# Two Mamba layers: delta and delta*u made chunk by chunk, a first batch on eight banks, grouped weight loads, and half of the expert norms inside layer 2

## The chip, the cores and the metric

One core of a Trainium2 chip runs the kernel. The metric is the time of one execution on the device in microseconds (us). A profiled execution comes with it: the hardware profiler wrote down when each instruction of the five engines ran. TensorE is PE in its rows (PEld is its weight load), VectorE is DVE, ScalarE is ACT, GpSimd is POOL, and SyncE, which here only issues transfers (DMAs), is SP.

## The reference

The input x is 8 batches x 512 positions x 256 features, float32. Four blocks follow each other, each with a residual and a layer norm without weights:

```python
x = _layernorm(x + _L0_attn_ref(x, ...), axis=-1)   # Mamba, 512 inner channels, 16 states, rank of dt 16
x = _layernorm(x + _L0_ffn_ref(x, ...), axis=-1)    # 8 experts, each token goes to the best one
x = _layernorm(x + _L1_attn_ref(x, ...), axis=-1)   # Mamba again, rank of dt 1
x = _layernorm(x + _L1_ffn_ref(x, ...), axis=-1)    # 256 -> 1024, butterflies, gelu, butterflies, -> 256
```

A Mamba block is, for every batch:

```python
x, z = split(hidden @ in_proj_w.T)
u = silu(causal_conv4(x) + conv_b)                       # per channel, 4 taps
dt_low, Bv, Cv = split(u @ x_proj_w.T)
delta = softplus(dt_low @ dt_proj_w + dt_proj_b)         # 512 channels x 512 positions
h[t] = exp(delta[t] * A) * h[t-1] + delta[t]*u[t]*Bv[t]  # 512 channels x 16 states
y[t] = sum_n h[t, n] * Cv[t, n] + u[t] * D
out = (y * silu(z)) @ out_proj_w.T
```

## The kernel before

**Batches, chunks and steps.** Each Mamba layer goes over its 8 batches (B = 8). The 512 channels are 4 chunks of 128 (C = 4). The recurrence puts 32 channels x 4 states on the 128 partitions, and one step treats 32 channels x 8 states as 128 partitions x 1024 elements; a batch has 32 steps (`STEPS`), 8 for each chunk. g counts batches over both layers, t counts steps.

**One step** is: ACT writes exp(delta*A) into a PSUM pair `ring` (`decays`); POOL multiplies `du_rep` (delta*u) by the B rows into one of six buffers `dbu` (`input_terms`, L532); DVE scans along time (L1236); the product of the state with the C rows is made by DVE (`read_out`, L1246), in every fourth step by POOL (L544, five steps behind its own queue); PE sums the states (`state_sum`). ACT can be two steps ahead of DVE (two ring halves) and POOL six (six `dbu` buffers): the term of step s waits until scan s-6 is done.

**The way of delta.** One batch ahead, ACT makes the softplus as ln(1 + exp(-|v|)) + relu(v): Abs and Relu from PSUM (L704, L705), Exp (L710) and Ln (L714), the last two over all four chunks at once. POOL then adds the two halves (`delta`, L514) and multiplies by u (`du`, L517) chunk by chunk. SP stores each chunk to DRAM (`store_chunk`, L325) and reads it back with each channel's row in all 4 places it is needed (`spread_chunk`, L336, 8 DMAs of 256 KB), into one of two halves of `delta_rep`/`du_rep`. The B and C rows take a similar way (`xdbl`, `rows_bc`, L309 and L318).

**Order.** Nothing schedules this at run time: every engine has its queue written out. Tables say behind which step of the running batch an engine does a piece for the next one: `PE_AT`, `ACT_AT`, `DVE_AT`, `POOL_AT`. So at step 25 of a batch POOL makes all eight chunk operations of the next batch. SP's queue per batch is: rows B (first half), four chunk stores, spread of chunk 0, the other rows, spreads of chunks 1 to 3.

```python
POOL_AT = dict(delta=25, norm=31)
if b < B - 1 and s == POOL_AT["delta"]:
    input_chunks(g + 1)
```

**Start of a layer.** The first batch has no batch before it to hide behind. All weights count on one semaphore (`w_loaded`), for which PE, ACT, POOL and DVE wait. The projections and convolutions of the four chunks go through the two PSUM banks of `pj`, two chunks at a time; one Silu over all chunks follows, then the small projections, then softplus and the eight POOL operations, and only then the store and the spread.

**Between the layers** stands the expert block. Its rows are scattered to `x_sorted` (zeroed first by one DMA of 5888 KB) and the results gathered back by indirect DMAs of POOL (`gather`, L611, four for each of 8 row groups, called experts e in the code). DVE adds them to x (L1424), takes statistics and applies the norm; POOL makes the power -1/2 (`norm_power`). All 8 of these stand before layer 2's first batch; POOL's `taps` (the diagonal weights of the convolution, L553) come behind them. (The code counts the layers 0 and 1; the text says layer 1 and layer 2.)

## Time and profile before

| | |
|---|---|
| median of three runs | 2864.92 us (2863.96 to 2866.54) |
| profiled execution, its own time | 2863.11 us |
| its span, first to last instruction | 2861.3 us |
| busy: PE, DVE, ACT, POOL | 65%, 65%, 46%, 66% of the span |
| layer 1, first scan to the last batch's first scan | 88.05 to 945.67 us |
| layer 2, first scan to the last batch's first scan | 1638.13 to 2495.61 us |

How to read it: a row of the timeline has the start and the length in us, the engine, the line of the code, the operation, what it writes and reads, how often it ran in a row, and in brackets the idle time before it and what ended that. A row of the waits says which engine waited on which, how long in total, how often and at most. Shares of busy time are means over stages with different limits; what a stage is worth is read inside it.

### The profile page before, as it was taken

To read this page: it belongs to the slowest core of one execution; us is meant where nothing else is said; L and a number is where in the kernel's file an instruction comes from. 1 tells how busy PE (TensorE), PEld (TensorE's weight loads), DVE (VectorE), ACT (ScalarE), POOL (GpSimd) and SP (SyncE) were. 2 spreads that over 40 slices of the span, in tenths; PEclk is the share of its full clock that TensorE was granted. 3 is DMA by queue.
4 is the path that set the end of the run, shared out by engine and by line. 5 is a ranking of instruction groups with operands and counts; after the bars stand their busy time and mean duration, and the time that the engine had idled before them with its cause. 6 is when DMAs were issued, how large, how long until landed. Compare 5 with 4: busy or idle time off the path is not lost. (4 is left out here: it accounts for less than half of the span.)

```text
span 2861.3 us, 27821 instructions
## 1 busy us (share of the span) xinstructions
PE 1853.8 (65%) x8664; PEld 891.1 (31%) x8664; DVE 1855.6 (65%) x1471; ACT 1312.5 (46%) x2428; POOL 1889.6 (66%) x1026
## 2 busy tenths in 40 slices
PE   5537466574856454799992474665757557456998
PEld 2102121211212134688881121211212112113665
DVE  0779889888988974000035097897888888894222
ACT  3556465655746530222230374646657465552221
POOL 1879888897898953881006288897978989792000
PEclk8768687786877675899996786877878778667999
DMA  5634526354362605686642435163443626241100
GB/s 194 151 83 97 131 47 147 93 116 103 75 147 52 155 31 182 223 298 206 194 127 92 105 74 139 39 158 94 103 113 65 147 67 141 83 95 55 42 32 22
DMA packets 196862, 323.30 MB, mean 113 GB/s; under 512 B 32497, under 2 KB 84081, under 8 KB 194434
## 3 DMA queue, kind: packets, MB, share of 16 engines
q1 hardware_dynamic: 190498, 294.52, 39.4%
q0 software_dynamic: 6240, 27.27, 2.6%
q8 instruction: 60, 0.98, 0.1%
q14 instruction: 64, 0.52, 0.1%
HBM read 256.18 MB, written 57.15 MB: 110 GB/s over the span
## 5 line engine op out<-in xcount | busy, mean ns | idle before, releaser
L532 POOL TENSOR_TENSOR dbu<-du_rep,rows_bc 128x1024 f32<-128x1024 f32 x512 | 1189.7, 2354 | 127.2 <-DMA du_rep<-chunk_scratch 107.2
L1236 DVE TENSOR_TENSOR_SCAN ring<-ring,dbu 128x1024 f32<-128x1024 f32 x384 | 877.1, 2284 | 221.1 <-ACT ring L737 157.0
L737 ACT ACTIVATE ring<-delta_rep,a_neg 128x512 f32<-128x512 f32 (+1 forms) x1024 | 658.6, 675 | 1.0 <-issue 0.2
L1002 PE MATMUL y<-prod,stack 128*32 128x512 f32 x2048 | 365.0, 848 | 432.9 <-POOL prod L544 414.6
L1246 DVE TENSOR_TENSOR prod<-ring,rows_bc 128x1024 f32<-128x1024 f32 x384 | 470.2, 1224 | 13.2
L735 ACT ACTIVATE ring<-zero_col 128x1 f32<-128x1 f32 x512 | 86.8, 170 | 678.8 <-DVE prod L1246 429.6
L1236 DVE TENSOR_TENSOR_SCAN dbu<-ring,dbu 128x1024 f32<-128x1024 f32 x128 | 292.1, 2282 | 156.2 <-POOL dbu L532 91.3
L544 POOL TENSOR_TENSOR prod<-dbu,rows_bc 128x1024 f32<-128x1024 f32 x128 | 300.8, 2350 | 12.8 <-DVE dbu L1236 12.8
L1002 PEld LDWEIGHTS y<-prod,stack 128*32 128x32 f32 x2048 | 72.8, 142 | 716.1 <-issue 679.7
L998 PE MATMUL y<-u,skip 32*32 32x512 f32 x512 | 114.0, 974 | 243.8 <-DVE prod L1246 141.7
L938 PE MATMUL pj<-xs,taps 32*32 32x512 f32 (+3 forms) x2048 | 230.4, 593 | 38.3 <-POOL taps L553 38.3
L514 POOL TENSOR_TENSOR delta<-delta,du 128x512 f32<-128x512 f32 x64 | 80.9, 1264 | 247.3 <-ACT du L714 247.3
L1397 DVE TENSOR_TENSOR yt<-pj,b 128x512 f32<-128x512 f32 x23 | 15.9, 692 | 328.9 <-PE pj L1129 328.9
L964 PE MATMUL pj<-xT,w_in 128*128 128x512 f32 x256 | 133.7, 669 | 66.9 <-ACT yz L719 64.1
L501 POOL TENSOR_SCALAR ve<-mv 128x4 f32<-128x4 f32 x32 | 7.3, 228 | 254.6 <-DVE mv L1272 253.4
L611 POOL DMA_INDIRECT yg<-y_sorted,dest x32 | 32.6, 1018 | 215.9 <-DMA y_sorted<-yt 207.1
L1129 PE MATMUL pj<-w,hid 128*128 128x256 f32 x736 | 162.7, 379 | 0.0
L1129 PEld LDWEIGHTS pj<-w,hid 128*128 128x128 f32 x736 | 138.1, 190 | 17.9
L954 PE MATMUL pj<-xd_row,w_dt 16*128 16x512 f32 (+1 forms) x128 | 92.4, 857 | 75.0 <-ACT delta L705 62.1
L927 PE MATMUL pj<-xT,w_in 128*128 128x512 f32 x256 | 123.3, 626 | 1.4 <-ACT xT L675 1.4
L938 PEld LDWEIGHTS pj<-xs,taps 32*32 32x32 f32 x2048 | 59.6, 105 | 206.9 <-issue 167.7
L1475 DVE TENSOR_TENSOR x<-x,pj 128x512 f32 x16 | 11.0, 688 | 165.6 <-PE pj L1208 165.6
(154 smaller groups left out, 2453.6 us busy)
## 6 DMA issues: line engine op xcount, KB each, us to landing
delta_rep<-chunk_scratch SPq DMA_DIRECT2D x256, 256.0 KB, 4.8
du_rep<-chunk_scratch SPq DMA_DIRECT2D x256, 256.0 KB, 7.6
w<-in_W SPq DMA_DIRECT2D x46, 1024.0 KB, 5.7
rows_bc<-xdbl_scratch SPq DMA_DIRECT2D x256, 128.0 KB, 7.5
chunk_scratch<-delta SPq DMA_DIRECT2D x64, 256.0 KB, 3.1
chunk_scratch<-du SPq DMA_DIRECT2D x64, 256.0 KB, 3.2
bf_w<-in_up_w POOLq DMA_DIRECT2D x7, 1024.0 KB, 7.5
bf_w<-in_down_w POOLq DMA_DIRECT2D x7, 1024.0 KB, 8.0
```

The source lines that it names most:

```text
L532: nc.gpsimd.tensor_tensor(out=dbu[:, t % DBU, :, :], in0=du_rep[:, c % 2, i:i + 1, :].broadcast_to([P, 2, L]), in1=rows_bc[:, 0, 2 * j:2 * ...
L544: nc.gpsimd.tensor_tensor(out=prod[:, t % PRODS, :, :], in0=dbu[:, t % DBU, :, :], in1=rows_bc[:, 1, 2 * j:2 * j + 2, :], op=ALU.mult).the ...
L737: a = nc.scalar.activation(ring[:, s % 2, i, i:L], delta_rep[:, c % 2, q, i:L], ACT.Exp, scale=a_neg[:, c, q, 2 * j + i:2 * j + i + 1])
L927: i = nc.tensor.matmul(pj[:, c % 2, :], w_in[:, k, c * P:(c + 1) * P], xT[:, k, :], start=(k == 0), stop=(k == K - 1))
L938: i = nc.tensor.matmul(pj[rows, c % 2, k:L], taps[rows, c, PAD - k, :], xs[rows, c % 2, 0:L - k], start=(k == 0), stop=(k == PAD), tile_po ...
L954: nc.tensor.matmul(pj[:, (c + 1) % 2, :], w_dt[low, c * P:(c + 1) * P], xd_row[low, :], start=True, stop=True).then_inc(dt_ps, 1)
L964: i = nc.tensor.matmul(pj[:, c % 2, :], w_in[:, k, DI + c * P:DI + (c + 1) * P], xT[:, k, :], start=(k == 0), stop=(k == K - 1))
L998: nc.tensor.matmul(y[rows, c % 2, :], skip[rows, c, :], half(u, g)[rows, c, :], start=True, stop=False, tile_position=(DL * q, DL * q))
L1002: m = nc.tensor.matmul(y[DL * q:DL * (q + 1), c % 2, :], stack[:, :], prod[:, (Q * n + q) % PRODS, i, :], start=False, stop=(j == PAIRS - ...
L1129: m = nc.tensor.matmul(banks[6 + s][:, r * D:(r + 1) * D], hid[:, f, r * P:(r + 1) * P], w2[:, s, f, :], start=(f == 0), stop=(f == FB - 1))
L1236: nc.vector.tensor_tensor_scan(out=term if by_pool(t) else decay, data0=decay, data1=term, initial=0.0, op0=ALU.mult, op1=ALU.add).then_in ...
L1246: nc.vector.tensor_tensor(out=prod[:, s % PRODS, :, :], in0=ring[:, s % 2, :, :], in1=rows_bc[:, 1, 2 * j:2 * j + 2, :], op=ALU.mult).then ...
```

## The change

1. POOL's eight chunk operations are no longer one piece. Chunk 0 of the next batch is made before step 28; chunks 1, 2 and 3 are made in the batch that uses them, before its steps 1, 8 and 15. SP stores chunk c just before it spreads it.
2. The first batch of a layer uses all eight PSUM banks: four projections go to `ring`, four convolutions to `pj` and `y`, each Silu comes straight from PSUM with its bias, the four dt products have a bank each, Ln goes chunk by chunk, and DVE instead of POOL makes the first batch's eight chunk operations.
3. Weights count on three semaphores: `w_in_loaded`, `chan_loaded` (convolution weights, biases, D) and `w_loaded` (the rest). The zeroing of `x_sorted` moves in SP's queue behind the spreads of layer 1's first batch.
4. Of the eight expert row groups only four (`EARLY`) are finished before layer 2; the others are gathered (step 5), added and measured (DVE, step 15), powered (POOL, step 21) and normalised (ACT, step 24) in layer 2's batches 0 to 3. `yg` has one buffer instead of two, and `taps` of layer 2 are made before the gathers.

```diff
+        w_in_loaded, chan_loaded = sem("w_in_loaded"), sem("chan_loaded")
...
-        DVE_AT = dict(gate=(18, 20, 27, 3), res=(23, 25), stats=26)
-        POOL_AT = dict(delta=25, norm=31)
+        DVE_AT = dict(gate=(18, 20, 27, 3), res=(23, 25), stats=26, expert=15)
+        POOL_AT = dict(delta=(28, 1, 8, 15), norm=31, gather=5, expert=21)
+        ACT_AT["expert"] = 24
+        EARLY = 4
+
+        NORMS = [("mamba", 0, b) for b in range(B)] + [("expert", 0, b) for b in range(EARLY)]
+        for b in range(B):
+            NORMS += [("expert", 0, b + EARLY)] if b + EARLY < B else []
+            NORMS += [("mamba", 1, b - 1)] if b else []
+        NORMS += [("mamba", 1, B - 1)]
...
+        def first_dt(c):
+            return (ring[:, 0, 1, :], ring[:, 1, 0, :], ring[:, 1, 1, :], y[:, 0, :])[c]
...
+                sp.dma_start(w_in[:, :, :], hbm[p + "w_in"].rearrange("(k p) e -> p k e", p=P)).then_inc(w_in_loaded, 16)
...
+                    sp.dma_start(dst, src).then_inc(chan_loaded, 16)
...
                 spread_state_rows(g, 0, 0)
-                for c in range(C):
-                    store_chunk(g, c)
+                store_chunk(g, 0)
                 spread_chunk(g, 0)
...
                 for c in range(1, C):
+                    store_chunk(g, c)
                     spread_chunk(g, c)
...
+                    if b == 0 and lay == 0:
+                        sp.wait_ge(zero_made, 1)
+                        sp.dma_start(x_sorted.rearrange("(n p) d -> p n d", p=P),
+                                     zero_row[:, :, :].broadcast_to([P, TILES * TR, D])).then_inc(sorted_zeroed, 16)
...
-            def input_chunks(g):
+            def input_chunk(g, c):
 
                 pool.wait_ge(ln_ready, g + 1)
                 pool.wait_ge(u_ready, g + 1)
-                for c in range(C):
-                    nc.gpsimd.tensor_tensor(out=delta[:, c, :], in0=delta[:, c, :], in1=du[:, c, :],
-                                            op=ALU.add).then_inc(delta_ready, 1)
-                    pool.wait_ge(delta_ready, C * g + c + 1)
-                    nc.gpsimd.tensor_tensor(out=du[:, c, :], in0=delta[:, c, :], in1=half(u, g)[:, c, :],
-                                            op=ALU.mult).then_inc(du_ready, 1)
+                nc.gpsimd.tensor_tensor(out=delta[:, c, :], in0=delta[:, c, :], in1=du[:, c, :],
+                                        op=ALU.add).then_inc(delta_ready, 1)
+                pool.wait_ge(delta_ready, C * g + c + 1)
+                nc.gpsimd.tensor_tensor(out=du[:, c, :], in0=delta[:, c, :], in1=half(u, g)[:, c, :],
+                                        op=ALU.mult).then_inc(du_ready, 1)
+
+            def make_taps(lay):
+                pool.wait_ge(stack_made, Q - 1)
+                pool.wait_ge(chan_loaded, 64 * (lay + 1))
+                ge(pool, conv_ps, C * B * lay)
...
-                input_chunks(lay * B)
+                if lay == 0:
+                    make_taps(0)
                 for b in range(B):
                     g = b + lay * B
                     for s in range(STEPS):
-                        if b < B - 1 and s == POOL_AT["delta"]:
-                            input_chunks(g + 1)
+                        for c in range(C):
+                            if s == POOL_AT["delta"][c]:
+                                if c == 0:
+                                    if b < B - 1:
+                                        input_chunk(g + 1, 0)
+                                elif b:
+                                    input_chunk(g, c)
                         input_terms(g, s)
...
+                        if lay and b + EARLY < B:
+                            if s == POOL_AT["gather"]:
+                                gather(b + EARLY)
+                            if s == POOL_AT["expert"]:
+                                norm_power(norm_no("expert", 0, b + EARLY), True)
...
-                gather(0)
-                gather(1)
-                for e in range(B):
-                    norm_power(B + e)
-                    if e + 2 < B:
-                        pool.wait_ge(gathered_added, e + 1)
-                        gather(e + 2)
+                make_taps(1)
+                for e in range(EARLY):
+                    gather(e)
+                    norm_power(norm_no("expert", 0, e))
             def gather(e):
 
+                ge(pool, gathered_added, e)
                 for i in range(TT):
                     t = e * TT + i
                     nc.gpsimd.indirect_dma_start(
-                        out=yg[:, e % 2, i, :], out_offset=None,
+                        out=yg[:, i, :], out_offset=None,
                         in_=y_sorted, in_offset=bass.IndirectOffsetOnAxis(ap=dest[:, t:t + 1], axis=0)
-                        ).then_inc(gathered[e % 2], 16)
+                        ).then_inc(gathered, 16)
...
+            def first_xs(g, c):
+
+                act.wait_ge(xin_ps, C * g + c + 1)
+                nc.scalar.activation(half(u, g + 1)[:, c, :], ring[:, c // 2, c % 2, :], ACT.Copy).then_inc(xin_sb, 1)
+
+            def first_u(g, c):
+
+                act.wait_ge(conv_ps, C * g + c + 1)
+                bank = pj[:, c % 2, :] if c < 2 else y[:, c % 2, :]
+                nc.scalar.activation(half(u, g)[:, c, :], bank, ACT.Silu, bias=chan[:, 0, c:c + 1]).then_inc(conv_sb, 1)
+
+            def first_delta(g, lay, R):
+
+                act.wait_ge(xdbl_ps, g + 1)
+                nc.scalar.activation(xd_row[0:2 * N + R, :], ring[0:2 * N + R, 0, 0, :], ACT.Copy).then_inc(xdbl_sb, 1)
+                for c in range(C):
+                    act.wait_ge(dt_ps, C * g + c + 1)
+                    bank = first_dt(c)
+                    nc.scalar.activation(du[:, c, :], bank, ACT.Abs, bias=chan[:, 1, c:c + 1])
+                    nc.scalar.activation(delta[:, c, :], bank, ACT.Relu, bias=chan[:, 1, c:c + 1]).then_inc(dt_sb, 1)
+                delta_exp(g)
+                act.wait_ge(sp_exp, g + 1)
+                for c in range(C):
+                    nc.scalar.activation(du[:, c, :], du[:, c, :], ACT.Ln,
+                                         bias=1.0).then_inc(ln_first if c < C - 1 else ln_ready, 1)
...
-                for c in range(0, C, 2):
-                    take_x(g, c)
-                    take_x(g, c + 1)
-                    take_conv(g, c)
-                    take_conv(g, c + 1)
-                pre_u(g)
-                pre_xdbl(g, R)
                 for c in range(C):
-                    take_dt(g, c)
-                delta_exp(g)
-                delta_ln(g)
+                    first_xs(g, c)
+                for c in range(C):
+                    first_u(g, c)
+                act.wait_ge(conv_sb, C * (g + 1))
+                act.sem_inc(u_ready, 1)
+                act.wait_ge(w_loaded, 16 * W_DMAS * (lay + 1))
+                ge(act, a_ready, lay)
+                nc.scalar.activation(a_neg[:, :, :, :], a_log[:, :, :, :], ACT.Exp).then_inc(a_exp, 1)
+                first_delta(g, lay, R)
...
+                        if lay and s == ACT_AT["expert"] and b + EARLY < B:
+                            normalise(b + EARLY, norm_no("expert", 0, b + EARLY))
...
+            def first_X(g, c):
+                pe.wait_ge(xT_sb, K * (g + 1))
+                for k in range(K):
+                    i = nc.tensor.matmul(ring[:, c // 2, c % 2, :], w_in[:, k, c * P:(c + 1) * P], xT[:, k, :],
+                                         start=(k == 0), stop=(k == K - 1))
+                i.then_inc(xin_ps, 1)
+
+            def first_conv(g, c):
+                pe.wait_ge(taps_made, g // B + 1)
+                pe.wait_ge(xin_sb, C * g + c + 1)
+                bank = pj if c < 2 else y
+                for k in range(DCONV):
+                    for q in range(Q):
+                        rows = slice(DL * q, DL * (q + 1))
+                        i = nc.tensor.matmul(bank[rows, c % 2, k:L], taps[rows, c, PAD - k, :],
+                                             half(u, g + 1)[rows, c, 0:L - k],
+                                             start=(k == 0), stop=(k == PAD), tile_position=(DL * q, DL * q))
+                i.then_inc(conv_ps, 1)
+
+            def first_rows(g, R):
+                low = slice(2 * N, 2 * N + R)
+                for c in range(C):
+                    pe.wait_ge(conv_sb, C * g + c + 1)
+                    i = nc.tensor.matmul(ring[0:2 * N + R, 0, 0, :], w_x[:, c, 0:2 * N + R], half(u, g)[:, c, :],
+                                         start=(c == 0), stop=(c == C - 1))
+                i.then_inc(xdbl_ps, 1)
+                pe.wait_ge(xdbl_sb, g + 1)
+                for c in range(C):
+                    nc.tensor.matmul(first_dt(c), w_dt[low, c * P:(c + 1) * P], xd_row[low, :],
+                                     start=True, stop=True).then_inc(dt_ps, 1)
...
+                pe.wait_ge(w_in_loaded, 16 * (lay + 1))
                 for c in range(C):
-                    pre_dt(g, R, c)
+                    first_X(g, c)
+                for c in range(C):
+                    first_conv(g, c)
+                pe.wait_ge(w_loaded, 16 * W_DMAS * (lay + 1))
+                first_rows(g, R)
...
-                    norm_experts(0, 1)
-                if lay:
-                    norm_experts(1, B // 2 - 1)
-                    norm_expert(B - 1, 0, 0)
+                    for e in range(1, EARLY):
+                        add_expert(e)
+                        norm_stats(e, norm_no("expert", 0, e))
+                        norm_apply(e, norm_no("expert", 0, e))
+                for c in range(C):
+                    if c < C - 1:
+                        dve.wait_ge(ln_first, (C - 1) * lay + c + 1)
+                    else:
+                        dve.wait_ge(ln_ready, g + 1)
+                    nc.vector.tensor_tensor(out=delta[:, c, :], in0=delta[:, c, :], in1=du[:, c, :],
+                                            op=ALU.add).then_inc(delta_ready, 1)
+                    dve.wait_ge(delta_ready, C * g + c + 1)
+                    dve.wait_ge(u_ready, g + 1)
+                    nc.vector.tensor_tensor(out=du[:, c, :], in0=delta[:, c, :], in1=half(u, g)[:, c, :],
+                                            op=ALU.mult).then_inc(du_ready, 1)
...
+                        if lay and s == DVE_AT["expert"] and b + EARLY < B:
+                            add_expert(b + EARLY)
+                            dve.wait_ge(norm_done, norm_no("expert", 0, b + EARLY))
+                            norm_stats(b + EARLY, norm_no("expert", 0, b + EARLY))
```

POOL's queue where a batch ends and the next begins. Before (L532 is a step's term, L544 a read-out, L514 and L517 make a chunk, L501 begins the norm's power), four chunks stand between the terms of steps 24 and 25:

```order
L532 TENSOR_TENSOR dbu<-du_rep,rows_bc 128x1024 x2
L514 TENSOR_TENSOR delta<-delta,du 128x512
L517 TENSOR_TENSOR du<-delta,u 128x512
...
L532 TENSOR_TENSOR dbu<-du_rep,rows_bc 128x1024 x2
L544 TENSOR_TENSOR prod<-dbu,rows_bc 128x1024
L532 TENSOR_TENSOR dbu<-du_rep,rows_bc 128x1024 x4
L544 TENSOR_TENSOR prod<-dbu,rows_bc 128x1024
L532 TENSOR_TENSOR dbu<-du_rep,rows_bc 128x1024
L501 TENSOR_SCALAR ve<-mv 128x4
```

The pair L514/L517 stands four times there (the rows left out are the other three). Now, from the term of step 27 to the next batch's step 7 (L562 is the term, L574 the read-out, L533 and L536 a chunk, L521 to L526 the norm's power):

```order
L562 TENSOR_TENSOR dbu<-du_rep,rows_bc 128x1024
L533 TENSOR_TENSOR delta<-delta,du 128x512
L536 TENSOR_TENSOR du<-delta,u 128x512
L562 TENSOR_TENSOR dbu<-du_rep,rows_bc 128x1024 x3
...
L562 TENSOR_TENSOR dbu<-du_rep,rows_bc 128x1024
L533 TENSOR_TENSOR delta<-delta,du 128x512
L536 TENSOR_TENSOR du<-delta,u 128x512
L562 TENSOR_TENSOR dbu<-du_rep,rows_bc 128x1024 x2
L574 TENSOR_TENSOR prod<-dbu,rows_bc 128x1024
L562 TENSOR_TENSOR dbu<-du_rep,rows_bc 128x1024 x4
```

One chunk stands behind step 27, the next behind step 0 of the batch that uses it.

SP's queue for one batch, with what each issue waits for. Before:

```order
L318 DMA rows_bc<-xdbl_scratch 32x2x512 [waits dbu_made,bc_stored]
L325 DMA chunk_scratch<-delta 128x512 [waits du_ready]
L325 DMA chunk_scratch<-du 128x512
...
L336 DMA delta_rep<-chunk_scratch 32x4x512 [waits dbu_made,dA_ready,dd_stored0]
L336 DMA du_rep<-chunk_scratch 32x4x512 x4
L318 DMA rows_bc<-xdbl_scratch 32x2x512 [waits dbu_made]
```

All four stores (three are left out) stand ahead of the spread of chunk 0. Now, from that spread to the spread of chunk 1:

```order
L355 DMA delta_rep<-chunk_scratch 32x4x512 [waits dbu_made,dA_ready,dd_stored0]
L355 DMA du_rep<-chunk_scratch 32x4x512 x4
L337 DMA rows_bc<-xdbl_scratch 32x2x512 [waits dbu_made]
L337 DMA rows_bc<-xdbl_scratch 32x2x512 [waits pool_prod,prod_made]
L344 DMA chunk_scratch<-delta 128x512 [waits du_ready]
L344 DMA chunk_scratch<-du 128x512
L355 DMA delta_rep<-chunk_scratch 32x4x512 [waits dbu_made,dA_ready,dd_stored1]
```

The store of chunk 1 now stands behind the row loads, and its spread must wait for that store's landing. (Rows that only continue an issue are left out.)

## Rows read from the trace of the kernel before

**Rows 1.** The waits, whole span: total us, times, longest us.

```profile
DVE ring L1236 <- ACT ring L737: 157.0, 22, 75.0
...
DVE dbu L1236 <- POOL dbu L532: 91.3, 14, 6.5
...
DVE ring L1236 <- POOL dbu L532: 64.0, 30, 5.7
```

**Rows 2.** Timeline of DVE in a middle batch of layer 2 and into the next.

```profile
2187.57 2.29 DVE L1236 TENSOR_TENSOR_SCAN dbu<-ring,dbu 128x1024 f32<-128x1024 f32 x1 [4.19 <-ACT ring L737]
...
2193.23 0.68 DVE L1253 TENSOR_TENSOR yz<-y,yz 128x512 f32<-128x512 f32 x1
...
2211.54 2.30 DVE L1236 TENSOR_TENSOR_SCAN ring<-ring,dbu 128x1024 f32<-128x1024 f32 x1 [0.41 <-ACT ring L737]
...
2221.63 2.29 DVE L1236 TENSOR_TENSOR_SCAN dbu<-ring,dbu 128x1024 f32<-128x1024 f32 x1 [6.53 <-POOL dbu L532]
...
2250.43 2.30 DVE L1236 TENSOR_TENSOR_SCAN ring<-ring,dbu 128x1024 f32<-128x1024 f32 x1 [4.13 <-POOL dbu L532]
```

**Rows 3.** Busy time by window, layer 1's last batch: us, PE, PEld, DVE, ACT, POOL.

```profile
945.67:1052.60 106.93, 43.52 (x200) 13.46 (x200) 105.36 (x70) 50.35 (x102) 94.33 (x44) 0.66 0.29 66
```

**Rows 4.** Timeline of POOL in the batch of rows 2.

```profile
2158.93 9.29 POOL L532 TENSOR_TENSOR dbu<-du_rep,rows_bc 128x1024 f32<-128x1024 f32 x4
...
2170.67 9.30 POOL L532 TENSOR_TENSOR dbu<-du_rep,rows_bc 128x1024 f32<-128x1024 f32 x4
...
2208.92 1.27 POOL L514 TENSOR_TENSOR delta<-delta,du 128x512 f32<-128x512 f32 x1 [10.09 <-ACT du L714]
...
2247.99 6.94 POOL L532 TENSOR_TENSOR dbu<-du_rep,rows_bc 128x1024 f32<-128x1024 f32 x3 [5.59 <-DMA du_rep<-chunk_scratch]
```

**Rows 5.** Timeline of SP's issues at the same place.

```profile
2235.54 2.13 SPq L336 DMA_DIRECT2D delta_rep<-chunk_scratch  x4
```

**Rows 6.** DMA issues of the page: count, KB each, median us from issue to landing.

```profile
chunk_scratch<-delta SPq DMA_DIRECT2D x64, 256.0 KB, 3.1
...
x_sorted<-zero_row SPq DMA_DIRECT2D x1, 5888.0 KB, 29.2
```

**Rows 7.** Timeline of PE, ACT, POOL and DVE before layer 1's first scan.

```profile
11.93 1.94 PE L918 MATMUL pj<-ident,x 128*128 128x128 f32 x8 [11.93 <-DMA a_log<-in_L_A_log]
14.56 6.04 PE L927 MATMUL pj<-xT,w_in 128*128 128x512 f32 x8 [0.69 <-ACT xT L675]
...
42.22 5.33 PE L945 MATMUL pj<-u,w_x 128*48 128x512 f32 x8 [4.03 <-ACT u L693]
...
55.87 1.28 ACT L710 ACT_TABLE_LOAD   x1
...
60.38 1.91 ACT L714 ACTIVATE du<-du 128x2048 f32<-128x2048 f32 x1
...
62.37 1.26 POOL L514 TENSOR_TENSOR delta<-delta,du 128x512 f32<-128x512 f32 x1 [49.34 <-ACT du L714]
...
85.29 16.18 POOL L532 TENSOR_TENSOR dbu<-du_rep,rows_bc 128x1024 f32<-128x1024 f32 x7 [12.64 <-DMA du_rep<-chunk_scratch]
...
88.05 2.30 DVE L1236 TENSOR_TENSOR_SCAN ring<-ring,dbu 128x1024 f32<-128x1024 f32 x1 [74.97 <-ACT ring L737]
```

**Rows 8.** Timeline of POOL, DVE and PE before layer 2's first scan.

```profile
1511.16 0.95 POOL L611 DMA_INDIRECT yg<-y_sorted,dest  x1 [0.30 <-issue]
...
1514.47 1.72 DVE L1424 SCALAR_TENSOR_TENSOR x<-yg,w_top,x 128x256 f32<-128x256 f32 x4 [9.59 <-DMA yg<-y_sorted,dest]
...
1518.14 0.24 POOL L501 TENSOR_SCALAR ve<-mv 128x4 f32<-128x4 f32 x1 [0.98 <-DVE mv L1272]
...
1522.06 1.94 PE L918 MATMUL pj<-ident,x 128*128 128x128 f32 x8 [16.16 <-issue]
...
1568.33 9.03 PE L938 MATMUL pj<-xs,taps 32*32 32x512 f32 x64 [38.31 <-POOL taps L553]
...
1638.13 2.30 DVE L1236 TENSOR_TENSOR_SCAN ring<-ring,dbu 128x1024 f32<-128x1024 f32 x1 [68.73 <-ACT ring L737]
```

90 lines of the change are left out of this document (35 added, 55 removed).

## The prediction

> **What bounds the kernel now.** I read the waits first, then the timelines of the engines through one change of batch, then the two starts of a layer. In the 14 places where one batch follows another inside a layer, VectorE is the engine that sets the pace, and it stands still for GpSimd: 91.3 us ahead of scans into `dbu` and 64.0 us ahead of scans into `ring`, 155.3 us in all [rows 1]. The timeline shows two stops per change of batch. The first (6.53 us, at 2221.63) is the eight chunk operations: GpSimd stood 10.09 us until ScalarE's Ln was done at 2208.9, then made eight operations of some 1.28 us, 10.3 us in all, while the six-deep lead in `dbu` ran out [rows 2, 4]. The second (4.13 us, at 2250.43) is the spread of chunk 0 of the new batch: SP issues it from 2235.54, behind four stores, and it is usable at 2247.99, 12.4 us later [rows 2, 4, 5]. A third stop has nothing to do with GpSimd: 4.19 us at 2187.57 behind ScalarE's Silu block, and 0.41 us behind its Ln [rows 2]. The starts of the layers come next: no scan before 88.05 us in layer 1, and 116.1 us from the first transposition (1522.06) to the first scan (1638.13) in layer 2 [rows 7, 8].
>
> **Middle batches.** Nothing is removed from the work; the eight operations move. The last batch of a layer has no successor and shows what VectorE needs without GpSimd's stops: 106.9 us, with one short wait for ScalarE of about half a us in it [rows 3]. With the Silu stop (4.19 less that half) and the Ln stop, a middle batch needs 106.9 + 3.7 + 0.4 = 111.0 us. Now GpSimd: from 2158.93 to 2170.67 four terms and one read-out take 11.74 us, so eight such groups are 93.9 us, the chunks 10.3 us, the norm's power about 2 us, together 106.2 us [rows 4]. It is 4.8 us below VectorE, but has idle places of its own, so I follow the data through:
>
> Chunk 0 stands behind the term of step 27, which is free once scan 21 is done; Ln ends at about that time, so the 10.09 us of standing shrink to some tenths. Chunk 0 would be made by 2211.5. Its store is issued at once (0.9 us), lands 3.1 us later [rows 6], and the spread takes 12.4 us [rows 4, 5]: usable near 2228. GpSimd in the meantime makes the terms of steps 28 to 31, a read-out and the power (five operations of 2.35 us and 2 us, to 2225.3), and waits some 2.5 us. VectorE, not stopped, would begin the new batch 28 us behind scan 24 at 2211.54, near 2239.6. The term is there at 2230.4, so the second stop is gone, too. Chunk 1 is made behind step 0, but SP can store it only when the read-out of step 29 has freed the C rows (2240) and they are issued (2242): store, landing and spread end near 2258.3, GpSimd asks at 2257.1, VectorE at 2265.5. Chunks 2 and 3 have over 12 us to spare. By step 15, with three chunks made, GpSimd's lead over VectorE has fallen to about 1 us; the Silu stop and the second half of the batch, which has one chunk only, build it up again. So I take both stops as gone: 155.3 less 14 short ones of 0.23 us gives 152 us. The margin is thin, and the range says so: if each of the 12 batches with three own chunks keeps 2 us, 128 us.
>
> **Layer 1's start** [rows 7]. Transpositions began at 11.93, when the last weight (a_log) was in; the projections at 14.56. With w_in alone awaited I let them begin at 9: 5.5 us (between 0, if w_in lands last, and 6.5). The projection and convolution products stay; the pass of Silu over all chunks goes, 4.0 us that TensorE stood at 42.22. The small products overlap with the last convolution and no longer wait for Relu: 3 us, an estimate between 0 and 5. The Exp table load (1.28 at 55.87) hides behind TensorE; Ln hands over a quarter, 1.91 less 0.7 = 1.2 us. The spread began 11.2 us after Ln (73.5, worked back from 85.29 by about 12): now two VectorE operations of about 0.7 us (the row at 2193.23 in rows 2 is one of that size), 0.9 us of issue and 3.1 us of landing, 5.5 us: 5.7 us. Sum 20.7, I take 21 us (12 to 26). The zeroing DMA, 29.2 us long [rows 6], is now issued near step 16 of the first batch; the next load that anyone waits for is that of chunk 0 behind step 27, over 35 us later: nothing, at the worst 5 us.
>
> **Layer 2's start** [rows 8]. Transposition to scan is 116.1 us here and 76.1 us in layer 1 (88.05 less 11.93); the 40.0 us between them are TensorE's wait for `taps`, which stood behind all eight gathers. They are made ahead of the gathers now, so 40.0 goes, and of layer 1's gain all but the weights' 5.5: 15.2. I take 55 us. What stands behind it: four expert groups one after another, since `yg` has one buffer: four gathers (1.25 us each with the gap), landing 3.3 us after the last issue (1511.16 to 1514.47), add and statistics 3.7 us (to 1518.14), power 1.3 us: about 12.4 us a group. The fourth is normalised near 1559; VectorE is needed for the first chunk near 1562. Were a group 2 us longer, 3 us come back.
>
> **Expert work inside layer 2.** VectorE gets 3.6 us in batches 0 to 3 at step 15. ScalarE's Silu block, for which VectorE stops 4.19 us at step 17, does not depend on it [rows 2], so it is covered; uncovered it costs 14 us. GpSimd gets four gathers and a power, 5.0 + 2.0 us. Batch 0 makes no chunks 1 to 3 and carries it. Batches 1 to 3 would need 106.2 + 7.0 + 2.5 = 115.7 against 111.0, and enter with little lead: 4.7 a batch, plus about 6 to rebuild the lead. I take 20 us (0 to 34).
>
> **Sum.** 152 + 21 + 55 - 20 = 208 us off the profiled execution's 2863.1: 2655. The median of the runs stood 1.8 us above that execution, so I say 2657 us.
>
> A rule that speaks against the gathers' new place: they took 0.95 us each beside VectorE's norm work [rows 8]. The Trainium skill, page "SBUF — State Buffer", section on the two separate sides, says that GpSimd cannot write the descriptors of its own DMAs while VectorE runs an operation that takes both ports. By that rule, if scans counted as such, each gather would wait; if they do not, nothing changes. No row shows a gather beside a scan.
>
> **Rivals.**
> A. GpSimd becomes the bound in middle batches, because a spread of 2 MB arrives later or it keeps less lead than I think. For it: 106.2 us of work plus 2.5 and 1.2 us of waits is 109.9 against 111.0. Against it: spread 0 now follows one store, not four. At 4 us in each of 12 batches, 48 us: 2705.
> B. Gathers are held up by VectorE: 16 in the loop, each behind one scan of 2.29 us [rows 2], 37 us: 2694.
> C. More is won: the gathers' batches lose nothing, and both starts reach their upper ends (5 and 8 us more): 2657 - 33 = 2624.
> D. Slower. The place is SP's queue: chunk 1's store stands behind row loads that wait for GpSimd's read-out of step 29, and the spread waits for the store. If that round trip, 16 us in my sum, is not hidden, VectorE stops before step 8 in every batch. It decides from 208/12 = 17.3 us a batch; with the 7 us of cover at step 8 (2265.5 less 2258.3) the trip would have to take 40 us. At 43 us: 2900.
> E. The chunks' new places change nothing since GpSimd waits for Ln anyway: only the starts win, 2865 - 76 = 2789. Against it: Ln stood at 2208.9 and step 28's term is wanted by VectorE 18 us later.
>
> **How the numbers follow.** My forecast 0.62 (its own range 2636 to 2685); A 0.17, B 0.05, C 0.10, D 0.03, E 0.03. The range 2624 to 2708 holds all but E, D and the tails of A and C. A difference of 0.2% (5.7 us) is what a measurement can tell. Only D is slower, and a small part of it lands near no change: faster 0.96, same 0.01, slower 0.03.
>
> **What would show it.** The middle batches run at about 111 us from first scan to first scan (116 in layer 2's batches 1 to 3); VectorE's waits for GpSimd fall from 155 to under 35 us, while the stops for ScalarE stay near 4.2; GpSimd's 10.09 us before the chunk is under 1 and its wait for the spread about 2.5. The first scan is at about 67 us, and in layer 2 about 61 us behind the first transposition. I am wrong if VectorE still stops before step 0, if it stops before steps 8 to 15 outside the gather batches, or if a start moves by less than half of what I say.

## The result

| | before | changed |
|---|---|---|
| median of 4 runs, us | 2864.44 (2861.25 to 2866.54) | 2651.38 (2649.07 to 2653.23) |
| profiled execution, us | 2863.11 | 2649.07 |
| its span, us | 2861.3 | 2647.3 |

The ratio of the changed kernel to the one before is 0.9257 (95% interval 0.9241 to 0.9273). The forecast was 2657 us in a range of 2624 to 2708. The total came out 6 us from it, but three of its terms were off by 16 us and more, not all to one side, so the closeness of the total is luck.

The page of the changed kernel, busy time and three of the rows of 40 slices:

```profile
PE 1841.1 (70%) x8664; PEld 895.7 (34%) x8664; DVE 1886.6 (71%) x1471; ACT 1314.2 (50%) x2446; POOL 1875.2 (71%) x1018
...
DVE  0999999999999924000032699999999999993222
...
POOL 0999999999999906880002689999999999980000
PEclk8868878788787665999997678787888878769999
```

VectorE has a 9 in every slice that lies wholly inside a layer. What its scans wait for, as the waits of its lines put it (first the engine and line, then total us, times, longest; the last line is from the view of one line's waits, total us and times):

```profile
DVE ring L1319 <- ACT ring L792: 33.2, 17, 13.0
...
DVE dbu L1319 <- ACT ring L792: 32.4, 13, 3.0
...
  POOL dbu L562: 1.6, 2
```

GpSimd's part fell from 155.3 us [rows 1] to 1.6, and ScalarE's from 221.9 (157.0 and 64.9) to 65.6. ScalarE's sums hold the idle time ahead of each layer's first scan, which belongs to the starts (75.0 and 68.7 us before, 13.0 and 12.6 now); behind the first scans it is 78.3 us before and 40.1 now. Then the two stops of one batch of layer 1, and two windows from one scan of step 24 to the next (length in us, busy us of PE, PEld, DVE, ACT, POOL, then TensorE's granted clock, the busy share of the DMA engines and GB/s):

```profile
449.62 2.29 DVE L1319 TENSOR_TENSOR_SCAN dbu<-ring,dbu 128x1024 f32<-128x1024 f32 x1 [3.00 <-ACT ring L792]
473.63 2.30 DVE L1319 TENSOR_TENSOR_SCAN ring<-ring,dbu 128x1024 f32<-128x1024 f32 x1 [0.44 <-ACT ring L792]
```
```profile
473.63:583.08 109.45, 75.97 (x378) 25.26 (x376) 105.19 (x71) 71.49 (x133) 104.63 (x54) 0.81 0.46 114
1810.53:1928.55 118.02, 79.88 (x384) 26.28 (x386) 116.69 (x83) 73.19 (x136) 110.91 (x62) 0.81 0.44 112
```

The stops of 6.53 and 4.13 us [rows 2] are gone, and the Silu stop is 3.00 where it was 4.19. The second window is a batch of layer 2 with an expert group in it: 8.6 us longer. VectorE's busy time grew most (105.19 to 116.69), GpSimd's from 104.63 to 110.91.

Cut at the first and last scan of each layer, the execution shows where the 214 us are:

| stretch | before | changed | gain | forecast |
|---|---|---|---|---|
| to layer 1's first scan | 88.05 | 66.55 | 21.5 | 21 |
| layer 1, first to last scan | 961.0 | 866.4 | 94.6 | 76 |
| from there to layer 2's first scan | 589.1 | 551.3 | 37.8 | 55 |
| layer 2, first to last scan | 960.8 | 903.6 | 57.2 | 56 (76 less 20) |
| the rest | 262.4 | 259.4 | 3.0 | 0 |

Two places of the changed kernel explain why the last two terms missed (the start of layer 2 and the expert work). VectorE in front of layer 2's first scan, and ScalarE's Exp that it waits for:

```profile
1405.55 1.46 DVE L1362 TENSOR_SCALAR x<-x,mv,rstd 128x256 f32<-128x256 f32 x4 [1.50 <-POOL rstd L522]
1435.86 0.19 DVE L1369 TENSOR_SCALAR a_neg<-a_neg 128x64 f32<-128x64 f32 x1 [28.85 <-ACT a_neg L824]
1435.97 1.67 DVE L1523 SCALAR_TENSOR_TENSOR x<-yg,w_top,x 128x256 f32<-128x256 f32 x4
...
1466.21 0.68 DVE L1380 TENSOR_TENSOR delta<-delta,du 128x512 f32<-128x512 f32 x1
...
1484.24 2.30 DVE L1319 TENSOR_TENSOR_SCAN ring<-ring,dbu 128x1024 f32<-128x1024 f32 x1 [12.64 <-ACT ring L792]
```
```profile
1433.36 0.69 ACT L715 ACTIVATE u<-y,chan 128x512 f32<-128x512 f32 x1 [2.74 <-PE y L990]
...
1435.50 0.26 ACT L824 ACTIVATE a_neg<-a_log 128x64 f32<-128x64 f32 x1
```

And VectorE and GpSimd inside batch 0 of layer 2, where an expert group is added:

```profile
1537.91 10.20 DVE L1523 SCALAR_TENSOR_TENSOR x<-yg,w_top,x 128x256 f32<-128x256 f32 x4
...
1540.47 7.36 POOL L562 TENSOR_TENSOR dbu<-du_rep,rows_bc 128x1024 f32<-128x1024 f32 x3
```

The four additions take 1.67 us at 1435.97, where GpSimd stands, and 10.20 us at 1537.91, where it multiplies.

### The profile page after: what moved, and what is told of

The parts are those of the page before. It is cut to its first block and busy times, and to the rows that moved or that the text cites. A ratio compares the mean times of both kernels' runs of the same rounds, so it can differ in the third digit from the quotient of the medians.

```text
span 2647.3 us, 27814 instructions
## 1 busy us (share of the span) xinstructions
PE 1841.1 (70%) x8664; PEld 895.7 (34%) x8664; DVE 1886.6 (71%) x1471; ACT 1314.2 (50%) x2446; POOL 1875.2 (71%) x1018
## 5 line engine op out<-in xcount | busy, mean ns | idle before, releaser
L562 POOL TENSOR_TENSOR dbu<-du_rep,rows_bc 128x1024 f32<-128x1024 f32 x512 | 1193.3, 2358 | 117.5 <-DMA du_rep<-chunk_scratch 86.2
L1087 PE MATMUL y<-prod,stack 128*32 128x512 f32 x2048 | 344.9, 806 | 185.5 <-DVE prod L1329 98.8
L574 POOL TENSOR_TENSOR prod<-dbu,rows_bc 128x1024 f32<-128x1024 f32 x128 | 301.7, 2357 | 28.6 <-DVE dbu L1319 28.6
L1083 PE MATMUL y<-u,skip 32*32 32x512 f32 x512 | 100.5, 867 | 284.7 <-DVE prod L1329 260.0
L1087 PEld LDWEIGHTS y<-prod,stack 128*32 128x32 f32 x2048 | 67.0, 134 | 441.5 <-issue 268.2
L521 POOL TENSOR_SCALAR ve<-mv 128x4 f32<-128x4 f32 x32 | 7.3, 227 | 292.8 <-DVE mv L1355 291.6
L1049 PE MATMUL pj<-xT,w_in 128*128 128x512 f32 x256 | 147.6, 729 | 91.6 <-ACT yz L774 87.1
L1023 PE MATMUL pj<-xs,taps 32*32 32x509 f32 (+3 forms) x1792 | 200.3, 589 | 6.7 <-ACT xs L736 6.6
L544 POOL TENSOR_TENSOR taps<-stack,conv_w 128x512 f32<-128x512 f32 x2 | 2.1, 1046 | 216.3 <-DMA y_sorted<-yt 209.9
L1039 PE MATMUL pj<-xd_row,w_dt 16*128 16x512 f32 (+1 forms) x112 | 87.0, 917 | 80.2 <-ACT delta L760 51.5
L1012 PE MATMUL pj<-xT,w_in 128*128 128x512 f32 x224 | 115.0, 661 | 29.0 <-ACT xT L704 29.0
L1083 PEld LDWEIGHTS y<-u,skip 32*32 32x32 f32 x512 | 11.7, 122 | 344.8 <-DVE prod L1329 294.4
L1049 PEld LDWEIGHTS pj<-xT,w_in 128*128 128x128 f32 x256 | 57.4, 236 | 199.2 <-ACT yz L774 112.5
```

Source lines behind the costliest of these rows:

```text
L562: nc.gpsimd.tensor_tensor(out=dbu[:, t % DBU, :, :], in0=du_rep[:, c % 2, i:i + 1, :].broadcast_to([P, 2, L]), in1=rows_bc[:, 0, 2 * j:2 * ...
L574: nc.gpsimd.tensor_tensor(out=prod[:, t % PRODS, :, :], in0=dbu[:, t % DBU, :, :], in1=rows_bc[:, 1, 2 * j:2 * j + 2, :], op=ALU.mult).the ...
L1012: i = nc.tensor.matmul(pj[:, c % 2, :], w_in[:, k, c * P:(c + 1) * P], xT[:, k, :], start=(k == 0), stop=(k == K - 1))
L1023: i = nc.tensor.matmul(pj[rows, c % 2, k:L], taps[rows, c, PAD - k, :], xs[rows, c % 2, 0:L - k], start=(k == 0), stop=(k == PAD), tile_po ...
L1049: i = nc.tensor.matmul(pj[:, c % 2, :], w_in[:, k, DI + c * P:DI + (c + 1) * P], xT[:, k, :], start=(k == 0), stop=(k == K - 1))
L1083: nc.tensor.matmul(y[rows, c % 2, :], skip[rows, c, :], half(u, g)[rows, c, :], start=True, stop=False, tile_position=(DL * q, DL * q))
```

## Experiments

All start from the changed kernel unless they say otherwise; times are medians of 4 runs (1 or 5 where said).

**1. What held the expert groups back at layer 2's start.** `a_neg`'s sign change moved behind them:

```diff
-                dve.wait_ge(a_exp, lay + 1)
-                nc.vector.tensor_scalar(a_neg[:, :, :, :], a_neg[:, :, :, :], -1.0, None, ALU.mult)...
                 if lay:
                     for e in range(1, EARLY):
                         add_expert(e)
                         ...
+                dve.wait_ge(a_exp, lay + 1)
+                nc.vector.tensor_scalar(a_neg[:, :, :, :], a_neg[:, :, :, :], -1.0, None, ALU.mult)...
```

> The changed kernel with one instruction moved: the VectorE product that turns the sign of a_neg (0.19 us) now stands behind the expert groups 1 to 3 in VectorE's queue, not ahead of them. Theory: it waits for ScalarE's Exp of a_log, which now comes behind the four Silus, so it held the three groups back by 28.85 us; without it the groups follow group 0 at 12.0 us each from 1407 and are done near 1443, before the first Ln (1448.9), so the first scan of layer 2 comes near 1467 instead of 1484.2, and the kernel takes 2651 - 17 = 2634 us (2631 to 2638). Rival: the groups are held by the one gather buffer and POOL's work, and the first scan by the spread of chunk 0; then the move gives under 4 us, 2647 to 2651.

Measured: 2635.69 us, 15.7 below. VectorE's timeline:

```profile
1414.53 1.67 DVE L1523 SCALAR_TENSOR_TENSOR x<-yg,w_top,x 128x256 f32<-128x256 f32 x4 [5.51 <-DMA yg<-y_sorted,dest]
...
1449.23 0.69 DVE L1380 TENSOR_TENSOR delta<-delta,du 128x512 f32<-128x512 f32 x1 [3.79 <-ACT du L729]
...
1467.31 2.30 DVE L1319 TENSOR_TENSOR_SCAN ring<-ring,dbu 128x1024 f32<-128x1024 f32 x1 [12.68 <-ACT ring L792]
```

Group 1 is added at 1414.53 instead of 1435.97, and the first chunk waits for ScalarE's Ln, no longer for the groups. The place of one instruction of 0.19 us in a queue cost 16 us.

**2. All groups ahead of the layer** (`EARLY = 8`).

> The changed kernel with all eight expert groups ahead of the first scan of layer 2 (EARLY = 8), none inside its batches. Theory: the four batches that held a group take 109.5 us again instead of 115 to 118, 32 us less in all, since VectorE's four additions no longer wait for POOL's products; the four more groups of 12.0 us each put the first scan of layer 2 back by 48 us, to 1532. Sum 2651 - 32 + 48 = 2667 us (2658 to 2674). Rival: the batches with expert work are longer because POOL is full there (5.0 us of gathers and 2.0 us of powers each); then they give back 20 us at most in all (2679).

Measured: 2662.58 us. The first scan is at 1533.23, as expected, and layer 2 takes 867.4 us from first to last scan instead of 903.6: the expert work inside it costs 36.2 us, 9 a batch. GpSimd's 20 us do not reach that, nor do VectorE's 3.5 us a group.

**3. What the additions wait for.** The four operations stand at one place with different operands. The second takes the scan's result in PSUM in place of x, and the third is a product alone; so the addition of x is left out of those two, and the kernel's output is not the reference's:

```diff
+                for i in range(TT):
+                    if i == 2:
+                        a = nc.vector.tensor_scalar(r, yg[:, i, :], w_top[:, t:t + 1], None, ALU.mult)
+                    else:
+                        a = nc.vector.scalar_tensor_tensor(
+                            out=r, in0=yg[:, i, :], scalar=w_top[:, t:t + 1],
+                            in1=ring[:, s % 2, 0, 0:D] if i == 1 else r, op0=ALU.mult, op1=ALU.add)
```

> The changed kernel; inside batches 0 to 3 of layer 2 the four 128x256 operations that add an expert's rows stand between the scan and the product of step 15 and differ in their operands: the first and the fourth as before (both inputs in SBUF), the second takes the scan's result in PSUM in place of x, the third is a product with the weight alone (one input, in SBUF), so the addition of x is left out of those two. Theory (VectorE's second read port is held by POOL for the whole of a running product of 2.36 us when both inputs lie in SBUF): the first and the fourth take 1 to 2.7 us, the second 0.5; the third tells whether one SBUF input with an SBUF output waits too: 0.3 to 0.5 if not, 1 to 2.7 if it does. Rival (the additions wait for a landing, a semaphore or x in another engine's hands, not for a port): all four take the same 2 to 2.5 us, or only the first is long.

Measured (1 run): 2632.35 us, layer 2's scans 888.9 us. The timeline in batch 1, VectorE and GpSimd:

```profile
1648.56 0.47 DVE L1539 SCALAR_TENSOR_TENSOR x<-yg,w_top,ring 128x256 f32<-128x256 f32 x1
1648.95 2.05 DVE L1537 TENSOR_SCALAR x<-yg,w_top 128x256 f32<-128x256 f32 x1
1650.82 2.40 POOL L574 TENSOR_TENSOR prod<-dbu,rows_bc 128x1024 f32<-128x1024 f32 x1
1650.92 2.57 DVE L1539 SCALAR_TENSOR_TENSOR x<-yg,w_top,x 128x256 f32<-128x256 f32 x1
1653.35 6.98 POOL L562 TENSOR_TENSOR dbu<-du_rep,rows_bc 128x1024 f32<-128x1024 f32 x3
```

The operation with one of its two inputs in PSUM took 0.47 us in all four batches. The product with its one input and its output in SBUF took 2.04 to 2.05 us in all four, and the two with both inputs in SBUF from 0.47 to 2.57. At 1650.92 the wait is plain: the addition ends 0.3 us behind GpSimd's product, and GpSimd's next starts there. A semaphore or a landing would have held up only the first of the four, and the second took 0.47 us between longer ones. The Trainium skill, page "SBUF — State Buffer", section "SBUF: two separate sides", says the same: VectorE and GpSimd share one pair of ports as an exclusive lock that whoever starts first keeps for its whole instruction, and a VectorE operation needs it in a two-port mode, or with two SBUF inputs against a GpSimd operation that reads SBUF. The trace agrees: 2.57 us with both inputs in SBUF, 0.47 with one in PSUM. An operation of 0.48 us thus costs up to a whole one of GpSimd's 2.36, and four in a row pay it four times (8.76 to 10.20 us in the four batches of the changed kernel).

**4. The main term by itself.** Only GpSimd's places are undone (`POOL_AT` delta at 25 four times, for the next batch); SyncE's order stays.

> The changed kernel with POOL's four chunks of delta and delta*u of the next batch back in one piece at step 25, SyncE's order of stores and spreads as in the changed kernel. Theory (POOL's piece of 18 us is what VectorE waited for): the two stops of VectorE per change of batch come back, with 9 to 11 us each change, 14 changes: 2651 + 130 to 155 = 2781 to 2806 us, middle batches of layer 1 near 119 to 122.5 us, and VectorE's waits for POOL at 110 to 155 us instead of 1.6. Rival (the gain came from SyncE, which stored four chunks before the first spread): POOL's piece is hidden behind the six terms it is ahead, and the kernel stays under 2690 us.

Measured: 2835.12 us, 184 more, above what either expected. Layer 1 takes 959.7 us from first to last scan, as before (961.0). The stops behind its first scan, summed by releaser, are 61.5 us for GpSimd and 52.9 for ScalarE (before: 77.6 and 39.4; changed: 0 and 25.2). So GpSimd's piece in one burst is the cause. SyncE's order alone is worth next to nothing in time: in layer 1 GpSimd's stop before step 0 is 1.3 to 2.5 us there instead of 3.7 to 5.8, but longer stops for ScalarE take its place. The burst also has a second effect that my account of waits for GpSimd alone had missed: without it ScalarE's stops shrink, too.

**5. Where ScalarE's stops come from.** In the kernel before, the convolutions of chunks 2 and 3 one step earlier, with ScalarE's copies of their input:

```diff
-        PE_AT = dict(..., X=(6, 6, 11, 11), conv=(8, 9, 13, 14), ...)
-        ACT_AT = dict(..., x=(8, 8, 13, 13), ...)
+        PE_AT = dict(..., X=(6, 6, 11, 11), conv=(8, 9, 12, 13), ...)
+        ACT_AT = dict(..., x=(8, 8, 12, 12), ...)
```

> The kernel before with that same move alone (convolutions of chunks 2 and 3 at steps 12 and 13, the copies of their input at 12). Theory: ScalarE's stops of VectorE, 39.4 us in layer 1 behind its first scan where the changed kernel has 25.2, come from the convolution that TensorE delivers late (ScalarE waits 2.67 or 4.43 us for it ahead of the Silu block), so they fall by 10 to 14 us in each layer, VectorE's waits for POOL stay at 155 us, and the kernel takes 2864 - 24 = 2840 us (2834 to 2852). Rival (VectorE's stop moves from ScalarE to POOL, whose piece of 18 us sets when the next batch goes on, whatever the Silu block does): 2860 to 2866, with longer waits for POOL.

Measured: 2841.00 us (ratio 0.9916, 0.9892 to 0.9940). The Silu and Ln stops of one batch of layer 1, and GpSimd's stop behind them:

```profile
747.99 2.29 DVE L1236 TENSOR_TENSOR_SCAN dbu<-ring,dbu 128x1024 f32<-128x1024 f32 x1 [3.00 <-ACT ring L737]
771.96 2.30 DVE L1236 TENSOR_TENSOR_SCAN ring<-ring,dbu 128x1024 f32<-128x1024 f32 x1 [0.40 <-ACT ring L737]
782.05 2.29 DVE L1236 TENSOR_TENSOR_SCAN dbu<-ring,dbu 128x1024 f32<-128x1024 f32 x1 [6.54 <-POOL dbu L532]
```

ScalarE's stops fall from 39.4 to 26.2 us in layer 1 (25.2 in the changed kernel), while GpSimd's stay (160.5 us in both layers, 155.3 before). They came from a late TensorE: in the trace of before ScalarE waits ahead of its Silu block, and TensorE had run at half its clock a few steps earlier (the timeline, then the window):

```profile
2177.17 0.69 ACT L688 ACTIVATE u<-pj,chan 128x512 f32<-128x512 f32 x1 [2.67 <-PE pj L938]
```
```profile
2129.00:2135.00 6.00, 0.00 (x0) 0.00 (x0) 5.96 (x4) 3.06 (x8) 6.00 (x3) 0.50 0.00 1
...
2147.00:2153.00 6.00, 6.00 (x25) 1.16 (x26) 5.96 (x4) 3.51 (x8) 5.85 (x3) 0.53 0.56 124
```

TensorE is busy all 6 us at a granted clock of 0.53 (its level of 1.2 GHz), after a stretch in which it had nothing to do. When the convolution itself runs (2173.47 to 2180.52) the clock is back at 1.00, so what reaches it is the delay. That the stops of VectorE for GpSimd brought it so far behind is how I read the two traces; this experiment shows only that the late convolution made the longer Silu stop, and what the lower clock alone costs was not tried.

**6. The first batch of a layer.** Its two parts undone one at a time: the eight banks, and the weight groups.

> The changed kernel with the first batch of each layer back on the two banks pj, as in the kernel before (projections and convolutions in pairs, Silu as one pass over all four chunks at the end); the weights in three groups, the Ln in four pieces and VectorE's chunks stay. Theory (the eight banks are worth the Silu pass and the small products, 4.0 + 3.0 us in layer 1): the first scan of layer 1 comes 7 us later, near 73.5 instead of 66.5; in layer 2 the Exp of a_log stands behind the Silus as well, so the first scan is late by the same 7 us or so: 2651 + 14 = 2665 us (2660 to 2672). Rival (PE's and ScalarE's pieces already overlap on two banks, or something else ends last at the start): under 4 us in all.

> The changed kernel with TensorE's first projection and ScalarE's first instruction behind all weights of the layer, as before the change. Theory: the trace of the changed kernel has its first projection at 10.89 us where before it was at 14.56, so the first scan of layer 1 comes 3.7 us later (near 70.2), and layer 2, whose weights lie ready, is as it was: 2651 + 3.7 = 2655 us. Rival (the 5.5 us of the prediction): 72 us. If the path goes through another load or wait in both kernels, the first scan moves by under 2 us.

Measured: 2660.96 us with two banks; 2654.69 (1 run) with one wait for all weights. The first scan of layer 1 is at 73.10 and at 70.82 (66.55 in the changed kernel), so the banks are worth 6.6 us and the weight groups 4.3 (the second from one run). In layer 2 the banks are worth nothing yet: on two banks Ln is ready near 1455, but VectorE is with its expert groups to 1472. The rival's rule (something else ends last there) holds for layer 2, my 7 us for layer 1 alone.

**7. Both remedies at once.** All groups ahead, a second gather buffer, groups 1 to 5 ahead of `a_neg` and the chunks, 6 and 7 behind; xT ahead of skip on ScalarE:

```diff
-        EARLY = 4
+        EARLY = 8
+        def rows_got(e, i):
+            return xs[:, i // 2, (i % 2) * D:(i % 2 + 1) * D] if e % 2 else yg[:, i, :]
```

> The changed kernel with all eight expert groups ahead of the first scan of layer 2 again, but with two gather buffers (the second is xs, which the first batch does not use), groups 1 to 5 ahead of the sign of a_neg and of the first batch's chunks, 6 and 7 behind them while the chunks are spread, and ScalarE's copies of xT ahead of skip. Theory: a group takes 7 us instead of 12, since only VectorE and POOL's power follow each other (1.67 + 1.41 + 0.38 + 1.5 + 1.46 us) while the next gather lands, so 1 to 5 are done by 1443 and 6 and 7 by 1464, the first scan stays near 1467 as with a_neg moved alone, and the four batches are 33.8 us shorter in all; 2635.7 - 33.8 - 2 = 2600 us (2594 to 2608). Rival (POOL's gathers, 4 us a group beside 1.5 for its power, and the landings set the pace at 10 us or more): the chunks come behind 1460, the first scan near 1490, and the time is 2620 or more.

Measured: 2600.50 us. A group takes 6.6 us (additions at 1408.60, 1415.27, ...), and layer 2 takes 866.2. The timeline ends the start with a surprise:

```profile
1465.37 9.48 DVE L1367 TENSOR_SCALAR x<-x,mv,rstd 128x256 f32<-128x256 f32 x4 [1.47 <-POOL rstd L525]
1474.77 2.28 DVE L1324 TENSOR_TENSOR_SCAN ring<-ring,dbu 128x1024 f32<-128x1024 f32 x1
```

Group 7's norm, 1.38 us for the four elsewhere, takes 9.48 beside GpSimd's first terms, and the first scan stands behind it. That is the wait of experiment 3 again, in the form with one input and an output in SBUF; experiment 9 tests it.

**8. Filling the Silu stop.** From the kernel of experiment 7: first the gate of chunk 0 at step 16 instead of 18, then also the norm's statistics of batch b at step 16 of batch b+2, then also the convolution a step earlier, as in experiment 5.

> As e7_ahead_two_buffers, and the gate of chunk 0 at step 16 instead of 18. Theory: VectorE stands still 3.00 us for ScalarE's Silu block behind step 16, and the gate (0.60 us of its queue) needs only the first half of that block, so it runs inside the stop: 14 batches with 0.6 less each, 8 us below e7_ahead_two_buffers, near 2592. Rival (the gate waits for the Silu as well and only moves the stop, or POOL, busy 104.6 of 109.45 us, sets the batch): no difference.

> As e8_gate16, and a layer norm's statistics (bn_stats and bn_aggr, 1.74 us of VectorE's queue) of batch b moved from step 26 of batch b+1 to step 16 of batch b+2, inside the same stop of 3.00 us. Theory: the stop falls to 0.7 us and a middle batch to 107.1 us: 12 batches with 1.74 less each, 20 us below e8_gate16, near 2572. Rival (POOL, busy 104.6 us of a batch and 1 us of power behind the statistics, becomes what VectorE waits for): half of it or less, and POOL's rows appear as releasers of the scans.

> As e9_stats_late, and the convolutions of chunks 2 and 3 on TensorE at steps 12 and 13 instead of 13 and 14, with ScalarE's copies of their input at step 12 instead of 13. Theory: in the later batches of a layer the stop for the Silu block grew from 0.67 to 1.4 and 1.9 us since ScalarE waited 2.67 us for the convolution ahead of that block; with it a step earlier the stop stays at 0.67 and the batches at 107.7 us: some 5 to 8 us off 2589.5, near 2583. Rival (ScalarE's copies stand in the way of its decays a step earlier, or the stop grows for POOL): no difference or slower.

Measured: 2600.77, 2589.49 and 2586.41 us (2584.48 to 2591.01). The same two stops with the gate moved:

```profile
449.26 2.29 DVE L1324 TENSOR_TENSOR_SCAN dbu<-ring,dbu 128x1024 f32<-128x1024 f32 x1 [2.40 <-ACT ring L797]
473.24 2.30 DVE L1324 TENSOR_TENSOR_SCAN ring<-ring,dbu 128x1024 f32<-128x1024 f32 x1 [1.01 <-ACT ring L797]
```

The Silu stop lost 0.6 us and the Ln stop gained 0.6: from step 17 to 24 VectorE waits for ScalarE at both ends, so work taken out of that stretch buys nothing. My theory fell. The statistics came from step 26, behind it, and they gained: a batch takes 107.7 us between Silu stops (336.47 to 444.21) instead of 109.45. The kernel gained 11 us in all and not 20: in the last batches of each layer the Silu stop grew again, to 1.35 to 1.86 us. With the convolution earlier the Silu stop is 0.67 from the third batch of each layer on, as expected, but in some of them a stop appears at step 19:

```profile
769.23 2.29 DVE L1327 TENSOR_TENSOR_SCAN dbu<-ring,dbu 128x1024 f32<-128x1024 f32 x1 [0.67 <-ACT ring L800]
776.75 2.30 DVE L1327 TENSOR_TENSOR_SCAN ring<-ring,dbu 128x1024 f32<-128x1024 f32 x1 [1.79 <-ACT ring L800]
794.77 2.30 DVE L1327 TENSOR_TENSOR_SCAN ring<-ring,dbu 128x1024 f32<-128x1024 f32 x1 [0.70 <-ACT ring L800]
```

No gain that the runs can tell. The move that gave 24 us in the kernel before (2864.85 beside it) gives nothing here.

**9. The last group clear of GpSimd.** As with the statistics moved, group 6 ahead of the chunks too.

> As e9_stats_late, with group 6 ahead of the first batch's chunks as well, so that only group 7 stands behind them. Theory: in e9_stats_late the four operations that apply group 7's norm (128x256, one input, in SBUF, output in SBUF) take 9.47 us for the four from 1456.98, beside POOL's first terms, where a group's four take 1.38 to 1.47 us while POOL stands; they end when the first scan begins (1466.38). With group 7 a group earlier they are over before POOL's first term, the groups 1 to 6 end within 1 us of the first Ln, and the first scan comes 18.1 us behind the first chunk, as with a_neg moved alone: 7 to 8 us earlier, 2589.5 - 7.5 = 2582 us. Rival (the first scan waits for the spread of chunk 0 or for ScalarE's first decays, and the applications only fill the time until then): it stays 25 to 26 us behind the first chunk, and the time at 2589.

Measured: 2577.16 us (5 runs, 2572.57 to 2584.51; ratio 0.9012, 0.8999 to 0.9025), the fastest of all, 74 us below the changed kernel:

```profile
1434.61 0.69 DVE L1386 TENSOR_TENSOR delta<-delta,du 128x512 f32<-128x512 f32 x1
...
1444.92 1.38 DVE L1370 TENSOR_SCALAR x<-x,mv,rstd 128x256 f32<-128x256 f32 x4 [1.47 <-POOL rstd L528]
...
1452.73 2.30 DVE L1327 TENSOR_TENSOR_SCAN ring<-ring,dbu 128x1024 f32<-128x1024 f32 x1 [6.43 <-ACT ring L800]
```

The norm is back at 1.38 us, and the first scan comes 18.1 us behind the first chunk instead of 26.0. So it was GpSimd's products that had made this norm long and the scan late. That is 7.9 of the 12.3 us between the medians; the rest the runs do not explain.

## Why the prediction came out as it did

**Middle batches: cause right, 36 us too little.** Both stops go, as the step on chunks 0 and 1 said, and GpSimd's 10.09 us before the chunk is 0.28 to 0.38 in every batch; experiment 4 shows that its burst is the whole of it. The wait for the spread of chunk 0, put at 2.5 us, is not there; GpSimd waits up to 2.35 us for the spread of chunk 1, put at 1.2, and VectorE notices neither. The step that missed is the term for ScalarE's stops: I counted only waits for GpSimd (152 of 155.3) and held the Silu stop at 4.19. It was itself longer than need be (3.86 to 4.85, and about 1 us more at the step before it in six of the 14 batches), since TensorE's convolution came late there (experiment 5), and fell to 3.00; with the other stops for ScalarE that is 39.4 to 25.2 us in layer 1 and, with all groups ahead (experiment 2), 38.9 to 26.1 in layer 2: 27 us for both. So 76 us a layer was 94.6, and in layer 2, by the kernel with all groups ahead (867.4), 93.4: 188 us instead of 152. Another 3 of the 36 are the short waits for GpSimd that I thought would stay; some 6 I did not trace. The prediction's own two figures disagreed here: a batch of layer 1 took 122.5 us (857.62 by 7), and with the 111.0 it forecast the 14 batches would have gained 161 us, not 152. The batch was 109.45.

**Layer 1's start: 21 forecast, 21.5 measured, by parts that were not all right.** The weights gave 4.3, not 5.5: ScalarE's copies of xT stood behind `skip`, which waits for `chan`, so the projections began at 10.89 and not at 9. In experiment 7, with the copies ahead of `skip`, they begin at 7.51 and the first scan is at 64.81:

```profile
7.51 9.97 PE L984 MATMUL ring<-xT,w_in 128*128 128x512 f32 x16 [0.84 <-DMA w_in<-in_L_w_in]
```

The banks gave 6.6 where 4.0 + 3.0 was said. What is left, 10.6 us, is the table load, the pieces of Ln, the chunks on VectorE and the spread, for which I had 1.3, 1.2 and 5.7 us. No run takes these apart, but the traces say where it lies: from the start of Ln to the issue of the first spread it was 13.1 us (60.38 to 73.52) and is 4.8 (47.49 to 52.25), so 8.4 us instead of 6.9; the remaining 2.2 lie ahead of Ln, the table load with its 1.3 among them, and behind the spread. The zeroing DMA in its new place held nothing up that VectorE waits for: layer 1's first batch takes 106.5 us, without a stop for GpSimd.

**Layer 2's start: 55 forecast, 38.9 measured from transposition to scan.** That `taps` no longer stand behind the gathers came true: the first convolution starts 12.3 us behind the transposition (1407.06 to 1419.40), where it was 46.3 (1522.06 to 1568.33), though this move was not tried alone. The step that failed is "four expert groups one after another", the fourth "normalised near 1559". The pace of 12.4 us a group was right (12.0). I had them begin behind group 0, but the queue of VectorE holds `a_neg`'s sign change between group 0 and group 1, and its input, ScalarE's Exp, is one of the things the change itself moved, to behind the Silus. The program's order showed it; I read the groups' length and not what stood ahead of them. Experiment 1 gives the 16 us back: there the first scan stands 58.2 us behind the transposition (1409.07 to 1467.31), forecast 61, and 77.2 in the changed kernel.

**Expert work: 20 forecast, 36.2 measured, by another way.** The step that failed is "so it is covered": VectorE's share was taken as 3.6 us from rows in which GpSimd stood [rows 8]. Beside its products the additions take 8.8 to 10.2 us, since four operations wait in turn for the port. The stop they were to hide in is 3 us long. GpSimd as the bound of those batches, which I gave as the reason, did not occur: it waits for VectorE's statistics there (2.23 us at 1550.06). Batches 1 to 3 were forecast at 116 us and took 117.4 to 118.1, near for the wrong reason, and batch 0, which was to carry its group for nothing, lost most (118.8 us, 107.7 in experiment 2).

**The rivals.** A did not come: GpSimd is busy 104.63 of 109.45 us and still is not waited for. B did not either: the 16 gathers in the loop took 0.94 to 1.22 us beside the scans, which have one operand in PSUM. The pair of ports behind the rule of the Trainium skill that I weighed there (page "SBUF — State Buffer", section "SBUF: two separate sides") did matter, from the other side: VectorE's additions waited for GpSimd's products (10.20 us at 1537.91), not GpSimd's gathers for VectorE. C's 2624 was beyond the changed kernel, but not beyond what its ideas allow. D and E are excluded by the 1.6 us of waits for GpSimd.

So the total was near by luck: 36 us too little in the batches met 16 too much at layer 2's start and a cost of the expert work that was 16 too low.

## What to carry to other kernels

When a stop goes, ask which other stops had been made longer by it: here 27 of the 188 us that the batches gained came from shorter stops for ScalarE, not from the waits for GpSimd that the change set out to remove. Before work is put behind another on a queue, look at what already stands in between and when its input now comes. And a short VectorE operation placed beside GpSimd's products is priced by its operands, not by its length alone: with one of two inputs in PSUM it ran through in every case here, with inputs and output in SBUF it paid up to a whole GpSimd instruction each time.
